# Ternary weights in two steps instead of three: one scaling written as int16, one clip to f16

### Which function is being tuned?

```python
def _weight_quant(w):
    scale = 1.0 / jnp.clip(jnp.mean(jnp.abs(w)), 1e-05, None)
    q = jnp.clip(jnp.round(w * scale), -1.0, 1.0) / scale
    return w + jax.lax.stop_gradient(q - w)

def _bitlinear(x, w):
    return jnp.einsum('...i,oi->...o', _act_quant(x), _weight_quant(w))

q = _rope(_bitlinear(normed, Wq)); k = _rope(_bitlinear(normed, Wk)); v = _bitlinear(normed, Wv)
out = softmax(q @ k.T * scale) @ v
x = x + _bitlinear(out, Wo)                    # then cross-attention and the expert layer
```

### What was edited?

The scaling writes its product straight into the f16 destination seen as int16 (the conversion rounds), and VectorE clips that int16 in place to -1, 0, 1 in f16. The third step and the constant `magic` are gone. Wv and Wk are scaled on GpSimd; of Wq's eight units ScalarE scales 0, 3, 4 and 7, GpSimd 1 and 5, VectorE 2 and 6; VectorE clips all. Wo's eight pieces are scaled on GpSimd, in the step in which ScalarE did it, and clipped by VectorE one step later; the ring buffer is freed by the scaling.

```diff
+def as_integers(w):
+    return w.bitcast(I16)
+
+def clip_integers(dve, w):
+    return dve.tensor_scalar(w, as_integers(w), 1.0, -1.0, ALU.min, ALU.max)
...
-        SCALED_ON_POOL = (3, 5, 7)
+        SCALED_ON_POOL = (1, 5)
+        SCALED_ON_DVE = (2, 6)
+        SCALED_ON_ACT = tuple(u for u in range(UNITS_Q) if u not in SCALED_ON_POOL + SCALED_ON_DVE)
...
             def scale_unit(u):
-                w = unit_in(u)
-                act.activation(w, w, ACT.Identity, scale=wr[:, WQ:WQ + 1], bias=magic[:]).then_inc(rounded_act, 1)
-
-            def limit_unit(u):
-                act.wait_ge(clipped[WQ], u + 1)
-                act.activation(unit_out(u), unit_in(u), ACT.Copy, bias=-MAGIC).then_inc(limited_act, 1)
+                act.activation(as_integers(unit_out(u)), unit_in(u), ACT.Copy, scale=wr[:, WQ:WQ + 1]).then_inc(rounded_act, 1)
...
-            def scale_piece(i):
-                w = raw[:, i % RAW_RING, :]
-                wait_piece(act, i)
-                if i == rounds[0]:
-                    act.wait_ge(wo_scaled, 1)
-                act.activation(w, w, ACT.Identity, scale=wr[:, WO:WO + 1], bias=magic[:]).then_inc(scaled, 1)
...
+            def scale_piece(i, step):
+                n, at, cols = pieces[i]
+                wait_piece(pool, i)
+                if i == rounds[0]:
+                    pool.wait_ge(wo_scaled, 1)
+                pool.tensor_scalar(as_integers(Wo[:, at:at + cols]), raw[:, i % RAW_RING, :], wr[:, WO:WO + 1], 0.0, ALU.mult,
+                                   ALU.add).then_inc(done[i % RAW_RING], 1)
+                if step > CTX_LOW_AT:
+                    pool.wait_ge(done[i % RAW_RING], i // RAW_RING + 1)
...
-                for i in pieces_at(step - 2):
+                for i in pieces_at(step):
                     if i in rounds:
-                        _, at, cols = pieces[i]
-                        pool.wait_ge(clipped, rounds.index(i) + 1)
-                        pool.tensor_scalar(Wo[:, at:at + cols], raw[:, i % RAW_RING, :], 1.0, -MAGIC, ALU.mult,
-                                           ALU.add).then_inc(done[i % RAW_RING], 1)
-                        if step > CTX_LOW_AT:
-                            pool.wait_ge(done[i % RAW_RING], i // RAW_RING + 1)
+                        scale_piece(i, step)
...
             def clip_piece(i):
-                w = raw[:, i % RAW_RING, :]
-                dve.wait_ge(scaled, rounds.index(i) + 1)
-                dve.tensor_scalar(w, w, MAGIC + 1, MAGIC - 1, ALU.min, ALU.max).then_inc(clipped, 1)
+                _, at, cols = pieces[i]
+                dve.wait_ge(done[i % RAW_RING], i // RAW_RING + 1)
+                clip_integers(dve, Wo[:, at:at + cols]).then_inc(clipped, 1)
```

More of the change, by code:

```diff
@@ L15 @@
 I32 = mybir.dt.int32
+I16 = mybir.dt.int16
 U8 = mybir.dt.uint8
@@ L168, in project @@
         ones = keep["ones"]
-        magic = sb("magic", [P, 1], F32)
         junk = sb("junk", [P, 2, D], BF16)
@@ L221, in project @@
         scaled = [sem(f"scaled{n}") for n in range(3)]
-        rounded_act, rounded_pool = sem("rounded_act"), sem("rounded_pool")
+        rounded_act, rounded_pool, rounded_dve = sem("rounded_act"), sem("rounded_pool"), sem("rounded_dve")
         rounded = [sem(f"rounded{n}") for n in range(3)]
-        clipped = [sem(f"clipped{n}") for n in range(3)]
         limited = [sem(f"limited{n}") for n in range(3)]
-        limited_act, limited_dve = sem("limited_act"), sem("limited_dve")
         cos_k, turned_k, k_hi, k_lo = sem("cos_k"), sem("turned_k"), sem("k_hi"), sem("k_lo")
@@ L236, in project @@
         KP = KC // 2
-        SCALED_ON_POOL = (3, 5, 7)
+        SCALED_ON_POOL = (1, 5)
+        SCALED_ON_DVE = (2, 6)
+        SCALED_ON_ACT = tuple(u for u in range(UNITS_Q) if u not in SCALED_ON_POOL + SCALED_ON_DVE)
         KEYS_AT = (1, 3)
-        LIMITED_ON_ACT = (3, 6)
-        LIMITED_ON_DVE = (7,)
-        LIMITED_ON_POOL = tuple(u for u in range(UNITS_Q) if u not in LIMITED_ON_ACT + LIMITED_ON_DVE)
         def unit_in(u):
@@ L319, in _ @@
             pe.wait_ge(ln_in, 32)
-            pe.wait_ge(fixed, 2)
+            pe.wait_ge(fixed, 1)
             for i in range(2):
@@ L353, in _ @@
                 n, kp = divmod(u, KP)
[L354 to L359, removed]
+                pe.wait_ge(limited[WQ], u + 1)
                 if u == KP:
@@ L449, in _ @@
             act.dma_start(pos_k[:], a["pos_k"]).then_inc(pos_k_in, 16)
-            act.wait_ge(fixed, 2)
             moments_of(2)
@@ L472, in _ @@
             for u in range(UNITS_Q):
-                if u not in SCALED_ON_POOL:
+                if u in SCALED_ON_ACT:
                     scale_unit(u)
@@ L476, in _ @@
                     lay_act(QT + u - 1)
-                if u == 2:
+                if u == 3:
                     values_high(0)
-                if u - 1 in LIMITED_ON_ACT:
-                    limit_unit(u - 1)
             for t in range(1, NT):
@@ L494, in to_integers, with divide @@
                 pool.tensor_scalar(y[t], y[t], sq[:, t:t + 1], MAGIC, ALU.mult, ALU.add).then_inc(q_magic, 1)
-            def divide(n, w):
+            def divide(n, w, dst):
                 pool.wait_ge(scaled[n], 1)
[L498 to L502, removed]
+                pool.tensor_scalar(as_integers(dst), w, wr[:, n:n + 1], 0.0, ALU.mult, ALU.add).then_inc(rounded[n], 1)
             def scale_unit(u):
[L505 to L510, removed]
+                pool.tensor_scalar(as_integers(unit_out(u)), unit_in(u), wr[:, WQ:WQ + 1], 0.0, ALU.mult, ALU.add).then_inc(rounded_pool, 1)
             def turn_keys(t):
@@ L533, in _ @@
             pool.wait_ge(raw_v_in, 16)
-            divide(WV, raw_v[:])
+            divide(WV, raw_v[:], Wt[:, :, KV:2 * KV])
             pool.wait_ge(raw_k_in, 16)
[L536 to L542, removed]
-            pool.wait_ge(scaled[WQ], 1)
[L544 to L551, removed]
+            divide(WK, raw_k[:], Wt[:, :, 0:KV])
+            for t in range(NT):
+                to_integers(t)
+            pool.wait_ge(scaled[WQ], 1)
+            for u in SCALED_ON_POOL:
+                scale_unit(u)
             for t in range(NT):
@@ L563, in _ @@
             ch = Chain(dve, dve_links)
-            dve.memset(magic[:], MAGIC).then_inc(fixed, 1)
             dve.memset(ones[:], 1.0).then_inc(fixed, 1)
@@ L611, in scale_of @@
                 dve.reciprocal(wr[:, n:n + 1], wm[:, n:n + 1]).then_inc(scaled[n], 1)
-            def clip(n, w):
-                return dve.tensor_scalar(w, w, MAGIC + 1, MAGIC - 1, ALU.min, ALU.max).then_inc(clipped[n], 1)
             def clip_unit(u):
@@ L618, in clip_unit @@
                     dve.wait_ge(rounded_pool, SCALED_ON_POOL.index(u) + 1)
-                else:
[L620 to L624, removed]
+                elif u in SCALED_ON_DVE:
+                    dve.tensor_scalar(as_integers(unit_out(u)), unit_in(u), wr[:, WQ:WQ + 1], None, ALU.mult).then_inc(rounded_dve, 1)
+                    dve.wait_ge(rounded_dve, SCALED_ON_DVE.index(u) + 1)
+                else:
+                    dve.wait_ge(rounded_act, SCALED_ON_ACT.index(u) + 1)
+                clip_integers(dve, unit_out(u)).then_inc(limited[WQ], 1)
             def turn(src, width, scale, t, buf, at):
@@ L672, in _ @@
             dve.wait_ge(rounded[WV], 1)
-            clip(WV, raw_v[:])
+            clip_integers(dve, Wt[:, :, KV:2 * KV]).then_inc(limited[WV], 1)
             dve.wait_ge(rounded[WK], 1)
-            clip(WK, raw_k[:])
+            clip_integers(dve, Wt[:, :, 0:KV]).then_inc(limited[WK], 1)
             largest(2)
@@ L900, in attend_and_finish @@
         raw_in = [sem(f"raw_in{i}") for i in range(RAW_RING)]
-        scaled, clipped, split_hi = sem("scaled"), sem("clipped"), sem("split_hi")
+        clipped, split_hi = sem("clipped"), sem("split_hi")
         done = [sem(f"done{i}") for i in range(RAW_RING)]
@@ L1204, in scores_cross @@
                 if u == 0:
-                    pe.wait_ge(fixed, 3)
+                    pe.wait_ge(fixed, 2)
                     pe.wait_ge(ctx_hi, len(context_parts))
@@ L1324, in _ @@
                 transpose_y(0, n)
-            for slot in range(RAW_RING):
-                pe.wait_ge(done[slot], len(range(slot, len(pieces), RAW_RING)))
+            pe.wait_ge(clipped, len(rounds))
             project_out_self(0, 0)
@@ L1470, in turn_wh @@
                 act.activation(whT[:, t, :], psX[i % 2][:, 0:P], ACT.Copy).then_inc(x_free[i % 2], 1)
-            act.wait_ge(fixed, 1)
             lay_stack(0, 0)
@@ L1494, in _ @@
                         split_high(i)
-                    else:
-                        scale_piece(i)
                 if step == CTX_OUT:
```

### What does the profiler show before the change?

How to read it: one execution, slowest core, us unless ns; L and a number is a source line. 1 busy time by engine, 2 the same in 40 slices (tenths; PEclk the granted TensorE clock), 3 DMA queues, 4 the chain that set the end, 5 groups by cost and what they waited for, 6 DMA issues and landing times.

```text
span 262.1 us, 5515 instructions; the slowest of 8 cores (259.5 to 262.1 us)
## 1 busy us (share of the span) xinstructions
PE 213.1 (81%) x2167; PEld 137.2 (52%) x2167; DVE 208.1 (79%) x398; ACT 155.4 (59%) x250; POOL 149.9 (57%) x170
## 2 busy tenths in 40 slices
PE   4601079999867879788998996989989999999984
PEld 2101065544334335465765663745889977564651
DVE  0639995599979999799999889987896844776764
ACT  0295774772635899986995794796327635433120
POOL 0001796686722599898588769852298956202130
PEclk9999999999999988999999997999999999999999
DMA  4999999100059822134322419757000000000004
GB/s 123 304 348 301 335 307 340 61 0 0 0 159 251 312 85 84 17 93 138 85 83 81 113 53 278 284 149 254 4 3 0 3 3 0 3 0 0 3 0 161
DMA packets 11612, 31.55 MB, mean 120 GB/s; under 512 B 4162, under 2 KB 4546, under 8 KB 10948
## 3 DMA queue, kind: packets, MB, share of 16 engines
q1 hardware_dynamic: 11008, 31.07, 37.1%
q10 hardware_dynamic: 580, 0.14, 0.3%
HBM read 30.14 MB, written 1.05 MB: 119 GB/s over the span
## 4 chain that ended last, share of the span: by engine, by line
PE 34%; DVE 24%; ACT 12%; issue 2%; DVEq 0%; ACTq 0%
PE a_psO L1149 9%; DVE a_nm L1640 8%; PE a_psM L1149 4%; DVE a_lo L1644 4%; PE a_psM L1175 3%; ACT a_pt L1391 3%; ACT a_junk L1402 2%; DVE a_raw L1667 2%; PE a_psC L1149 2%; ACT kB_hi L1417 2%; PE a_psS L1086 2%; DVE Wo L132 2%; ACT wq_hi L1396 1%; PE a_psM L1058 1%; PE a_psO L107 1%
## 5 line engine op out<-in xcount | busy, mean ns | idle before, releaser
L1567 POOL TENSOR_TENSOR a_lo<-a_pt 128x512 f16<-128x512 f32 x40 | 48.5, 1232 | 17.3 <-ACT a_pt L1391 17.2
L1391 ACT ACTIVATE a_pt<-a_psS 128x512 f32<-128x512 f32 x64 | 36.5, 586 | 13.1 <-PE a_psS L1086 13.0
L1640 DVE TENSOR_REDUCE a_nm<-a_psM 128x1 f16<-128x512 f32 x60 | 39.3, 685 | 2.3 <-PE a_psM L1058 2.3
L1086 PE MATMUL a_psS<-a_st 97*128 97x512 f16 x64 | 25.4, 396 | 4.1 <-ACT a_pt L1391 3.6
L1058 PE MATMUL a_psM<-a_st 96*128 96x512 f16 x60 | 22.8, 387 | 4.0 <-DVE a_nm L1640 3.7
L1101 PE MATMUL a_psO<-heads,a_pt 128*128 128x33 f16 x256 | 25.8, 180 | 0.2
L1102 PE MATMUL a_psO<-heads,a_pt 128*128 128x32 f16 x256 | 25.4, 178 | 0.0
L1103 PE MATMUL a_psO<-heads,a_lo 128*128 128x33 f16 x256 | 25.4, 178 | 0.0
L1101 PEld LDWEIGHTS a_psO<-heads,a_pt 128*128 128x128 bf16 x256 | 22.2, 98 | 5.4 <-issue 1.4
L1102 PEld LDWEIGHTS a_psO<-heads,a_pt 128*128 128x128 bf16 x256 | 21.2, 98 | 4.5 <-issue 0.8
L1644 DVE TENSOR_TENSOR a_lo<-a_pt 128x512 f16<-128x512 f32 x24 | 21.0, 895 | 0.2 <-ACT a_pt L1391 0.2
(11 more groups left out here) (309 smaller groups left out, 704.8 us busy)
## 6 DMA issues: line engine op xcount, KB each, us to landing
p_raw_q<-wqT SPq DMA_DIRECT2D x8, 512.0 KB, 23.1
a_raw<-woT SPq DMA_DIRECT2D x8, 512.0 KB, 3.7
xt<-x SPq DMA_DIRECT2D x4, 512.0 KB, 8.8
Wo<-wo_nat SPq DMA_DIRECT2D x4, 512.0 KB, 22.6
a_raw<-wq SPq DMA_DIRECT2D x4, 512.0 KB, 6.0
a_pt<-wout SPq DMA_DIRECT2D x4, 512.0 KB, 7.4
a_raw<-wout SPq DMA_DIRECT2D x3, 512.0 KB, 8.9
p_nat_k<-wk_nat SPq DMA_DIRECT2D x1, 1024.0 KB, 12.4
```

The source lines that it names most:

```text
L1086: pe.matmul(psS[step % 2][:], st[0:97, g % ST_RING, 0, c * P:(c + 1) * P], st[0:97, g % ST_RING, 1 + pr, :], start=True, stop=True).then_i ...
L1391: act.activation(pt[:, h % 3, c, :], psS[step % 2][:], ACT.Exp).then_inc(s_free, 1)
L1567: ins = pool.tensor_tensor(lo[:, h % 3, c, :], pt[:, h % 3, c, :], pt_hi[h % 3][:, c, :], ALU.subtract)
L1640: dve.tensor_reduce(nm[:, g % 2, t, pr:pr + 1], bank_of(w)[0][:], AX.X, ALU.max, negate=True).then_inc(m_free, 1)
```

### How fast was the old version?

| | before |
|---|---|
| time, median of 3 (range) | 264.8 us (264.06 to 267.56) |
| profiled execution, span of the slowest core | 262.1 us (cores 259.5 to 262.1) |
| busy PE / DVE / ACT / POOL | 213.1 / 208.1 / 155.4 / 149.9 us |
| chain of waits, share of the span | PE 34%, DVE 24%, ACT 12% |
| of it DVE a_raw L1667, the clip of Wo | 2% |
| granted TensorE clock, die 0 / die 1 | 0.992 / 0.987 |

### What happened to the run time?

Change in run time: +0.71%.

The kernel became slower: 266.9 us (median; 265.15 to 269.7) against 264.75 us (264.06 to 267.56), a ratio of 1.0071 with a 95% interval of 1.0049 to 1.0092. That is 2.2 us more. The forecast was 262.3 us with a range of 258.5 to 266.0, so the side and the range were both missed.

The account below looks back on a forecast made before the run. TensorE was taken to bound the Wq stage, VectorE the attention loop. 3.5 - 1.5 + 1.2 = 3.2 us, plus 0.2 from the first stage, less about 0.9 at TensorE, gave 2.5 us: 262.3 us, range 258.5 to 266.0.

Parts of the forecast that it names:

- Cheaper clips, 3.5 us off VectorE: Attention loop: Wo's eight clips take about 7 us; if 16-bit operands halve them, 3.5 us leave VectorE.
- Nothing to gain where Wq is prepared: First stage, Wq made ternary: TensorE sets the pace, so 0 to 0.5 us gained, 0.2 us in the sum.
- VectorE waits some tenths for GpSimd at several pieces, 1.5 us in all: Attention loop: GpSimd's scaling of Wo finishes later than ScalarE's did, so VectorE waits; 1.5 us taken back.
- no more for ScalarE, 1.2 us gained: Attention loop: VectorE's single wait for ScalarE's scaling of Wo goes, gaining 1.2 us.
- The strongest way to slower: Wo's eight pieces: waits for GpSimd, 1.2 us each, 9.6 against 4.7 us saved, giving 270 us; slower by over 2%: 0.07.
- ScalarE's part was slack: Attention loop: ScalarE is freed of eight Wo scalings, 9.8 us, most of it slack.
- VectorE is the limit in the loop, so 2.5 us come through: Attention loop: VectorE busy 28.72 of 30.00 us, TensorE close behind and withholding about 0.9; total gain 2.5 us.

### Why was the prediction wrong?

**The main cause.** The kernel took 266.9 us instead of 264.75 because GpSimd's scaling of one of the eight pieces of Wo, the second, starts 0.13 us ahead of a subtraction of VectorE. The subtraction then takes 1.53 us instead of 0.68, the clip of Wo after it, which meets GpSimd's next subtraction, 1.26 instead of 0.42, and TensorE waits 1.33 us for the next row maxima; behind that wait its clock fell to the lower level on seven of eight cores. With only that scaling put on ScalarE the kernel took 264.1 us, 2.8 us less; with the first piece put there instead of the second, 267.0 us. Such a meeting was not new: in the kernel before, subtraction and clip of the fourth piece took 1.43 and 1.53 us on six cores, with a wait of TensorE of 0.71 us and no fall of the clock behind it. In the changed kernel that one is still there on seven cores (1.27 and 1.26 us), with no wait of TensorE above 0.4. New is one that TensorE waits for 1.33 us.

**Cheaper clips, 3.5 us off VectorE: right for a clip by itself, mis-sized as a sum.** The forecast took the 16-bit clip to cost half of the f32 one. Its median was 0.42 us against 0.69. The Trainium skill, "VectorE: DVE Perf Modes", "The perf-mode tier table", has `tensor_scalar` on bf16 in SBUF in a 4x mode and on fp32 in a 2x mode; the trace comes near that factor of two, 0.42 against 0.69 rather than 0.35. But the eight clips together went from 7.0 to 5.8 us on most cores, 1.2 us less. At 0.42 us each they would have taken 3.4; three of them met GpSimd and took 1.26, 1.26 and 1.13 us. The 7.0 us that the forecast halved held such lengthening already, 1.53 and 1.29 us where 0.69 was the rule.

**Nothing to gain where Wq is prepared: right, with a miss at its end.** The forecast put 0.2 us there. Between 42 and 61 us TensorE was busy 18.66 of 19.00 us before and after. With the projections changed alone the kernel took 265.06 us, a ratio of 0.9984 (0.9957 to 1.0011). Not foreseen: GpSimd, done sooner, starts later work (1.16 us each) as VectorE makes its last two rotary additions, which took 1.55 and 1.39 us instead of 1.25 and 0.69. The first exponential came 0.75 us later for it. With GpSimd held back until after the first addition 0.7 us of that went, and the kernel took 266.4 us, not told apart from the changed one.

**VectorE waits some tenths for GpSimd at several pieces, 1.5 us in all, and no more for ScalarE, 1.2 us gained: the step that failed.** There was one such wait, 2.0 us, at the seventh piece, the same place where VectorE had waited 1.2 us for ScalarE, so that this gain did not come; two steps later it was made good. The cost came as longer instructions instead, 0.85 and 0.84 us at the second piece, with no wait recorded at them. The forecast priced GpSimd as a producer to be waited for, not as a user of the same memory, though the rows before held the sign: eight clips of the same size took 0.68 us at best and 1.53 at worst. The Trainium skill, "SBUF — State Buffer", "Who interferes with whom", says that a VectorE instruction with two inputs in SBUF, or in one of the two-port modes, contends with GpSimd for a pair of ports that they share, that the first to issue holds the pair for its whole instruction while the other stands, and that `tensor_reduce` on trn2 never meets this. The trace agrees: the subtraction was 0.85 us longer, behind the 0.99 us that were left of GpSimd's scaling, and the clip 0.84 us longer behind GpSimd's next subtraction, and the row maxima beside them kept their 0.68 to 0.69.

**The strongest way to slower: the right engine, another mechanism.** It had VectorE wait for GpSimd's scaling at each of eight pieces, and 270 us. It was one new collision, at one piece.

**ScalarE's part was slack: wrong in effect.** The 9.8 us that left ScalarE were indeed mostly slack for ScalarE. But in the kernel before, scaling there left GpSimd idle (0.82 us, waiting for ScalarE's exponential) just as VectorE ran its subtraction and clip, 0.68 us each. The idle time kept the two apart: in the changed kernel it was 0.17 us at that place, and 0.97 with that one scaling put back on ScalarE.

**VectorE is the limit in the loop, so 2.5 us come through: too large.** At step 28 the exponentials ran 0.7 us ahead of the kernel before, and at steps 34 and 35, ahead of the collision, they were level again; TensorE was busy for all of 123 to 130 us in either kernel (7.00 of 7.00 us, but for one core after), so what VectorE saved there bought nothing. With the second piece's collision removed the 64 steps took 85.3 us, or 86.1 with a fall of the clock near 160 us, against 87.2 before, with such a fall: 1.1 us gained at equal clocks, 1.9 without the fall. That kernel was faster than the one before by a ratio of 0.997 (0.9941 to 0.9999), 0.8 us and not 2.5.

**What the clock added.** On the one core whose clock did not fall at the collision, the steps lagged by 1.42 us at step 39 and were level with before by step 63 (87.1 against 87.2 us). On six others the clock fell to its lower level within 1 us of the end of TensorE's wait, for 3.4 us, and they ended the steps at 87.7 to 87.8. On the slowest, the clock stayed low for 10.2 us, fell again near 164 us, and the steps took 91.0. Falls are there before too, at 137 to 139 or 159 to 161 us and on four cores near 95, so it is not one more on every core. In the timed runs the median core took 262.6 us instead of 261.0 and the slowest 265.1 instead of 263.0 (in the profiler's measure of spans). Moving one scaling took the fall near 132 us away on all eight cores, so that fall follows from the collision.

**Left open.** Why some cores keep the lower clock for 10.2 us and others for 3.4 was not found. Nor was why the last exponential to the first product of Wo took 7.2 us on every core before and up to 8.5 after; it took up to 8.2 us with the projections changed alone and up to 10.3 with Wo changed alone, and no run tested it. A kernel with both collisions removed, the second piece's and the rotary additions', was not tried.

### What carries over to other kernels?

When work moves to GpSimd, look at the timeline for which VectorE instruction will run at that moment and what both read and write, and not only at who waits for whom: a collision shows here as one instruction at two to three times its minimum length, with no wait beside it. A spread between the shortest and longest of equal instructions, before the change, is a sign that the two engines already meet: here the one clip of 1.53 us began 0.24 us behind a subtraction of GpSimd. Read slack on a third engine as a spacer too, and if one of several equal moves is bad, move that one alone, and look whom the next one meets then: with the second piece scaled two steps later, TensorE's wait of 1.3 us came back at the third.

### What did the runs show of the hardware that was not expected?

- A delay of 1.7 us on VectorE, in a loop of 87 us, became a 1.33 us wait of TensorE behind which the granted clock fell to half on seven of eight cores. On core 3 the stretch from 128 to 132 us had the full clock, with TensorE busy for 3.42 us of it. Five of the kernels have one wait of 1.33 to 1.34 us on each core, and the clock fell within 2 us of its end on 34 of these 40 cores. Behind the waits of 0.5 and 0.7 us in the kernels with the second piece moved it fell on none. The wait alone does not decide it: one core of the changed kernel waited 1.33 us and kept its clock, and with the second piece two steps later four cores did.
- The lower clock lasted 3.4 us on most cores and 10.2 us on one, in the same program. With the first piece on ScalarE four cores had the long form.
- GpSimd's instruction of 1.12 us, begun 0.13 us ahead of VectorE's, cost VectorE's subtraction 0.85 us: most of the 0.99 us that were left of it.
- Clips of 128 x 1024 from int16 to f16 in place took 0.414 us at best; scaling 128 x 1024 from f32 to int16 took GpSimd 1.11 us at best, near its f32 to f16 shift (1.04 at best, 1.48 at most).
